# The order of VectorE's work at the ends of windows in a three-layer graph network

## What was changed

At odd ends `targets_of_end` moves behind `finish`; at even ends `norm` moves behind `add_halves` and `own_part`. No operation is added or left out, and only VectorE's order changes.

```diff
                 def window_end(w1):
 
-                    targets_of_end(L, w1, w1 + 1, w1 + 1)
                     with dve.If((w1 & 1) > 0):
                         with dve.If(w1 > FIN_AT):
                             finish(L, tile_at(w1, FIN_AT))
                         dve.nop()
+                        targets_of_end(L, w1, w1 + 1, w1 + 1)
                         add_halves(L, w1, 0)
                     with dve.Else():
+                        targets_of_end(L, w1, w1 + 1, w1 + 1)
+                        add_halves(L, w1, 1)
+                        if L == 0:
+                            own_part(tile_at(w1, 0))
                         if L != 1:
                             with dve.If(w1 > NORM_AT):
                                 norm(L, tile_at(w1, NORM_AT))
                             dve.nop()
-                        add_halves(L, w1, 1)
-                        if L == 0:
-                            own_part(tile_at(w1, 0))
                     dve.nop()
```

## What the kernel has to compute

```python
# layer 0: graph convolution, residual, normalization
deg  = segment_sum(ones, dst) + 1;  dinv = rsqrt(deg)
x    = layernorm(x + segment_sum(dinv[src]*dinv[dst] * (x @ W)[src], dst)
                   + dinv*dinv * (x @ W) + b + t_emb @ Wt + bt)
# layers 1 and 2: mean over the edges, weights, own row
def sage(x, Wl, Wr, b):
    mean = segment_sum(x[src], dst) / maximum(cnt, 1)
    return mean @ Wl.T + x @ Wr.T + b
h = relu(sage(x, Wl1, Wr1, b1))
x = layernorm(x + sage(h, Wl2, Wr2, b2))
```

## The kernel as it stood

| | |
|---|---|
| time, median of 3 runs | 2831.53 us (2828.72 to 2832.21) |
| time of the profiled execution, its span | 2828.9 us, 2827.1 us |
| TensorE busy | 2575.2 us, 91% of the span |
| TensorE busy from 1600 to 1900 us, from 2200 to 2500 us | 293.29 us, 296.52 us |
| VectorE busy | 1147.6 us, 41% |
| VectorE busy from 2500 to 2827 us | 153.64 us |
| ScalarE busy | 551.9 us, 20% |
| GpSimd busy | 1949.7 us, 69% |
| chain of waits that ended last: TensorE, issue, DMA, GpSimd, VectorE | 73%, 10%, 6%, 6%, 2% |

### One profiled run, no edit

The page is one execution under the profiler, slowest core; times in us unless marked ns, Lnnn a source line. Parts: engine busy times, 40 slices in busy tenths (PEclk is TensorE's granted clock), DMA queues, the critical chain, the costliest instruction groups (busy, mean ns, idle before and its releaser), DMA issues.

```text
span 2827.1 us, 54731 instructions
## 1 busy us (share of the span) xinstructions
PE 2575.2 (91%) x9821; PEld 967.3 (34%) x9823; DVE 1147.6 (41%) x2470; ACT 551.9 (20%) x1265; POOL 1949.7 (69%) x2042
## 2 busy tenths in 40 slices
PE   7557777889999989999999999998999999999998
PEld 6422222222233333333333333333333333333333
DVE  8653344344445551222233333442233333444444
ACT  0200111122222221111111222221111122222222
POOL 1067777777777737776777777774777777777774
PEclk9997889999999999999999999999999999999999
DMA  5477777888888847787788888887777777777775
GB/s 204 169 213 199 205 206 217 248 249 249 252 263 253 253 139 244 235 249 234 240 249 257 252 253 258 255 261 215 238 230 227 233 235 238 238 235 236 229 232 167
DMA packets 230235, 654.19 MB, mean 231 GB/s; under 512 B 39294, under 2 KB 40912, under 8 KB 230182
## 3 DMA queue, kind: packets, MB, share of 16 engines
q0 software_dynamic: 161280, 528.61, 63.2%
q1 hardware_dynamic: 46356, 84.02, 8.2%
q10 hardware_dynamic: 22578, 41.30, 4.3%
HBM read 602.43 MB, written 52.15 MB: 232 GB/s over the span
## 4 chain that ended last, share of the span: by engine, by line
PE 73%; issue 10%; DMA 6%; POOL 6%; DVE 2%; DVEq 1%; ACT 0%; SPq 0%; ACTq 0%; POOLq 0%
PE sum_ps L1338 34%; PE prod_ps L1332 16%; PE root_ps L1349 12%; POOL raw L559 6%; PE dense_ps L1365 5%; DMA raw<-table,idx_ring 3%; PE aggT_ps L1323 2%; DMA raw<-rows,idx_ring 2%; PE selfT_ps L1383 2%; PE root_ps L1220 1%; PE sum_ps L1343 1%; DMA table<-stage 1%; PE root_ps L1280 1%; DMA selfbuf<-rows 1%; DVE oh_hi L611 0%
## 5 line engine op out<-in xcount | busy, mean ns | idle before, releaser
L559 POOL DMA_INDIRECT raw<-rows,idx_ring x1344 | 1277.3, 950 | 503.2 <-issue 445.0
L1338 PE MATMUL sum_ps<-raw,oh 128*64 128x512 f32 x4032 | 996.9, 616 | 72.9 <-DMA raw<-table,idx_ring 41.4
L559 POOL DMA_INDIRECT raw<-table,idx_ring x672 | 662.6, 986 | 256.7 <-issue 238.1
L1332 PE MATMUL prod_ps<-W_left,aggT 128*128 128x512 f32 x1176 | 549.3, 610 | 17.0 <-DVE X L864 7.4
L1338 PEld LDWEIGHTS sum_ps<-raw,oh 128*64 128x64 f32 x4032 | 271.9, 139 | 650.9 <-issue 648.7
L939 DVE TENSOR_TENSOR oh<-iota_ps,dst_rel 128x512 f32<-128x512 f32 x253 | 175.0, 692 | 609.0 <-PE sum_ps L1338 585.8
L1349 PE MATMUL root_ps<-W_right,selfT 128*128 128x512 f32 x784 | 364.4, 608 | 22.7 <-issue 15.5
L1097 ACT ACTIVATE half_sum<-sum_ps 64x512 f32<-64x512 f32 x294 | 174.7, 594 | 883.7 <-PE sum_ps L1343 785.5
L1338 PE MATMUL sum_ps<-raw,oh_next 128*64 128x512 f32 x1176 | 317.3, 618 | 0.3 <-issue 0.3
L1332 PEld LDWEIGHTS prod_ps<-W_left,aggT 128*128 128x128 f32 x1176 | 216.6, 194 | 236.6 <-issue 226.5
L1349 PEld LDWEIGHTS root_ps<-W_right,selfT 128*128 128x128 f32 x784 | 141.6, 190 | 239.8 <-issue 230.2
(11 more groups left out here) (213 smaller groups left out, 1399.4 us busy)
## 6 DMA issues: line engine op xcount, KB each, us to landing
selfbuf<-rows ACTq DMA_DIRECT2D x101, 256.0 KB
raw<-rows,idx_ring POOLq DMA_INDIRECT x1344
selfbuf<-table ACTq DMA_DIRECT2D x50, 256.0 KB
rows<-X SPq DMA_DIRECT2D x49, 256.0 KB
rows<-hbuf SPq DMA_DIRECT2D x49, 256.0 KB
X<-rows SPq DMA_DIRECT2D x49, 256.0 KB
out<-X SPq DMA_DIRECT2D x48, 256.0 KB
table<-stage SPq DMA_DIRECT2D x21, 512.0 KB, 4.6
```

Source lines behind the costliest of these rows:

```text
L559: nc.gpsimd.indirect_dma_start(out=raw[:, n, j, :], out_offset=None, in_=tables[L][:, :], in_offset=bass.IndirectOffsetOnAxis(ap=idx_ring[ ...
L1332: last = mm(product(L, t1), aggT[:, k * P:(k + 1) * P], W[0][:, k, :], start=(k == 0), stop=(k == KD - 1))
L1338: return mm(sum_ps[j * H:(j + 1) * H, bank:bank + D], of[:, j, :], raw[:, n, j, :], start=fresh, stop=False, skip_group_check=True)
```

## On the chip

Change in run time: -0.21%.

The kernel with the change takes 2826.85 us (median of 16 runs, 2821.45 to 2830.34), the kernel before 2831.22 us (16 runs). The ratio is 0.9979 with a 95% interval of 0.9972 to 0.9987, that is 5.9 us less (3.7 to 7.9).

A forecast was written before the change was run, and what follows sets the result against it. The prediction took TensorE to bound the kernel where the change acts. Some 60% of 9.0 us of bank waits plus 0.5 us of the sums, about 6 us off 2831.5, gave 2826 us, range 2820.5 to 2831.5.

The forecast's parts named there:

- a sum of waits taken away, 5.4 us on the bank and 0.5 us for the sums: TensorE's waits for VectorE: some 60% of 9.0 us on the product bank, plus 0.5 us of the sums, about 6 us off.
- the targets can wait: Odd ends: targets come some 1 us later, but TensorE asks for them only at the next end, behind 3.68 us of products.
- the read comes about 1.3 us earlier: Odd ends: with the read of the old products first, it comes about 1.3 us earlier, the copy before the targets included.
- most of the 9.0 us goes: Odd ends: most of TensorE's waits for VectorE to empty the product bank, 7.4 us and 1.6 us, should go.
- 1.4 us of waits for the sum go too, and perhaps 1 us where a layer ends,: Even ends: normalization leaves the front of the sum, which can remove 1.4 us of waits and perhaps 1 us at layer ends.
- time saved is lost in waits for gathered rows (41.4 us): First layer: TensorE also waits 41.4 us for gathered rows; time saved before such a wait is lost in it.
- The bound of 10.4 us: TensorE's waits for VectorE's reads and sums: 10.4 us is all that the two reorderings can give back on TensorE.
- The way to the other side: Normalization behind the sum's wait delays VectorE's next odd end: 0.1 us at each of 98 pairs, 10 us more, 2841 us; slower 0.05.

## Review

### Why the time came out as predicted, for reasons that were half right

The forecast was 2826 us, from 2820.5 to 2831.5, and 2826.85 us was measured (ratio 0.9979, 0.9972 to 0.9987). The main cause, as far as the runs part the two halves, is the one that was named: at odd ends TensorE, busy 91% of the span, waited for VectorE to read the bank of products, and the read now comes ahead of the next targets. With the odd ends alone changed the ratio was 0.9981 (0.9971 to 0.9992), that is 5.4 us less, and with the even ends alone 0.9990 (0.9979 to 1.0001). One more VectorE operation of 0.95 us ahead of that read in the kernel before cost 7.9 us, and behind it nothing clear of the noise (ratios 1.0028 and 1.0001, the latter 0.9989 to 1.0014).

That the forecast met the time to 1 us is in part luck. It was a sum of waits taken away, 5.4 us on the bank and 0.5 us for the sums. In the profiles, TensorE's waits for the bank and the sums together fell by only 1.1 us with the change (10.4 to 9.3 us), and by 1.5 us with the odd ends alone, where the bank's fell from 9.0 to 2.1 us and the sums' rose from 1.4 to 6.8 us. A gain that was not foreseen, some 4 us in the first tiles of layer 0, and losses that were not foreseen, at the ends of layers, also went into the time. What the odd half gains beyond the 1.5 us is not accounted for by these waits.

**That the targets can wait** was right. They are made beside 3.68 us of products, and no wait of TensorE's matmuls for them appears.

**That the read comes about 1.3 us earlier** was right, and a little low: from the end of a tile's products to the start of their read the median fell by 1.6 us in each layer.

**That most of the 9.0 us goes** was right up to the last three tiles of a layer and wrong there. In the full change 5.3 us stay, in four waits of up to 2.24 us, at tiles 47 to 49 of layer 0 and tile 49 of layer 2. There TensorE arrives earlier and finds VectorE itself behind.

**That 1.4 us of waits for the sum go too, and perhaps 1 us where a layer ends,** had the wrong sign. Those waits grew to 4.0 us. And the older tile's normalization, 0.55 us and a reciprocal, taken from ahead of the last sum, landed ahead of the read of the bank that the layer's last products wait for. TensorE's pause ahead of the last products grew from 0.78 to 1.60 us in layer 2 and from 1.37 to 2.24 us in layer 0, and the products after it ran slower in these profiles: in layer 2 eight matmuls took 5.23 us at a granted clock of 0.70 in place of 3.67 us at 1.00, in layer 0 6.1 in place of 5.4 us. From the first products of tile 48 to the read of tile 49's that is 3.2 us more in layer 2 and 2.6 us in layer 0. How much of it is the clock varies: with operations added to the change's first tiles the pause in layer 2 was 1.51 us, and the eight took 3.67 us. With the read put ahead of these normalizations the pauses were 0.78 us (layer 2) and 0.99 us (layer 0) and the ratio 0.9961 (0.9948 to 0.9973).

**That time saved is lost in waits for gathered rows (41.4 us)** was a poor ground for taking only 60%. The two lie mostly in different places: in layer 0 TensorE first waited for the bank at 810 us, ahead of the products of tile 28, and of the 41.4 us only 0.7 us lie behind 740 us. A little may be lost in this way: with the change 3.3 us of such waits lie behind 740 us, 3.6 us in its second profile. But the kernel before with one more operation behind the read, which saved nothing, had 2.8 us there, so this is not shown. What did take part of the gain was the end of layers 0 and 2.

**What was missed altogether** is the even half's real gain. In the first 16 tiles of layer 0 neither TensorE nor VectorE sets the pace but GpSimd, with one gather behind the other and 0.30 us between: before, the gathers' durations (276.6 us) and the time between them (85.3 us) fill 361.9 of the 362.5 us of the stretch. The bound of 10.4 us, all that TensorE waits for VectorE, left this path out. From the first products of tile 1 to those of tile 16, eight profiles with the even half in layer 0 (one with 33 idle operations on PSUM added) took 358.3 to 360.9 us, and five without it 362.5 to 364.1 us. The durations of the gathers in it sum to 272.8 to 275.0 us and to 276.6 to 278.5 us, so the gathers' own length is the whole difference, about 4 us in the means. Between the profile before and that of the change the stretch differs by 1.6 us only. GpSimd's gathers in it (count, busy us, mean ns, idle us in front), before:

```profile
L559 POOL DMA_INDIRECT raw<-table,idx_ring x281 | 277.6, 988 | 85.6 <-issue 78.0 <-PE sum_ps L1338 7.6
```

And after:

```profile
L559 POOL DMA_INDIRECT raw<-table,idx_ring x281 | 275.9, 982 | 85.7 <-issue 77.4 <-PE sum_ps L1339 8.2
```

A gather takes 0.946 us alone, and longer beside a VectorE operation that reads both operands from SBUF. Shown by force: 33 operations of 1.21 us made that stretch 383.3 us with SBUF operands and 358.5 us with one operand from PSUM.

The Trainium skill, "SBUF — State Buffer", section "SBUF: two separate sides", says that VectorE and GpSimd share a pair of ports which an operation with two SBUF inputs locks for its whole length against a GpSimd operation that reads SBUF. The trace agrees: the gather that began during an added operation with two SBUF inputs took 1.90 us and ended 0.82 us behind the end of it. Which of the overlaps the new order takes away was not isolated: that the even half shortens the gathers is measured, by which neighbour only argued. In the first 16 tiles of the kernel before, gathers took 11.8 us over 0.946 us each, 8.6 us of it beside the operations that prepare the edge counts (`oh_src`, `oh_key`) and 2.6 us beside `own_part`; in the change it was 10.1 us, 7.6 and 1.6 of it there.

**The way to the other side** (normalization delays the next odd end) exists. With the even ends alone changed the waits on the bank grew from 9.0 to 17.5 us and layer 2's long stretch from 754.9 to 760.0 us. In the full change the earlier read at odd ends hides it: that stretch took 753.5 us. So the two halves help each other there.

What stays open is where the rest of the gain lies. The stretch from tile 16 to tile 48 of layer 0 became 4.7 us shorter between the two profiles, and TensorE's idle time explains 1 us of that. The rest is its clock: the profile before shows the lower level for 13.7 us of this stretch (from 678, 739 and 791 us on), that of the change for 3.4 us. All three lie ahead of the first wait on the bank, at 810 us, so this part is not the bank's doing, and ten of the fourteen profiles show the last of them, with either order. In the other profiles with the odd half the stretch took 399.9 to 402.7 us, in the two with the odd ends as before and nothing added ahead of the read 403.1 and 403.8 us, so some 2 us there may be the odd half's.

### What to carry to other kernels

When an engine that serves the bottleneck has several duties at one point of a loop, list who asks for each and how soon; put first the one whose user comes next, and behind it what is needed only an iteration later. Check the order once more where the loop ends, since what was moved behind the last useful duty of an iteration lies ahead of the first duty of the tail. And ask of each stage which engine sets its pace: here one reordering of VectorE's work changed TensorE's waits and, where GpSimd set the pace, the length of its gathers. Set a sum of waits taken away against the waits that are left: those may only have moved to the end.

### What the runs showed of the hardware

- A gather of 128 rows issued by GpSimd took 0.946 us in the median, beside nothing or beside VectorE operations with a PSUM operand (in the fourteen profiles, of some 3500 gathers that ran beside the making of `oh` and no other VectorE operation none took over 0.96 us). Every gather that began while the added operation with two SBUF operands ran ended 0.81 to 0.93 us behind the end of that operation. Of those that began 0.12 to 0.41 us ahead of it, seven did too, and so took up to 2.44 us; the others took 0.95 us.
- The last eight matmuls of a layer follow pauses of TensorE. At the end of layer 1, where it paused 0.78 us, they took 3.7 us in every profile, at 2.4 GHz. At the end of layer 0 in the change, where it paused 1.7 us ahead of the transposes and 2.24 us ahead of the products, they took 6.1 and 6.4 us in its two profiles, a part of them at 1.2 GHz (granted clock 0.60 and 0.57 over their window). With pauses between these both occurred, with the same kernel too: behind 1.0 us, 5.4 us in one profile and 3.7 us in the next.
- One more VectorE operation of 0.95 us delayed the one behind it by 0.40 us only; VectorE had stood idle there for 0.38 us, put down to issue, and the neighbours' records overlap by 0.17 us.
